# Products of zeros on TensorE ahead of some expert products of a two-sided transformer layer

## The diff under test

`keep_warm` runs n products of zeros, 256 columns wide in bf16, into a bank whose content nobody needs at that point. `warm_amid(c)` waits until the shared down product of chunk c-1 has been read out of `tb0` and then runs two such products. Eight run ahead of the first group of each mixture, and two ahead of the first products of eleven other groups (7, 8, 11 to 15, 18 to 21).

```diff
+            def keep_warm(bank, n):
+                for _ in range(n):
+                    pe.matmul(bank[:, 0:D], zero[:, 0:P // 2].bitcast(BF16), zero[:, 0:D // 2].bitcast(BF16), start=True, stop=True)
+
+            def warm_amid(c):
+                pe.wait_ge(q["x_added"], 2 * c)
+                keep_warm(tb0, 2)
...
             turn_expert(0)
             turn_expert(1)
+            keep_warm(rl1, 8)
             expert_in(0)
...
             turn_expert(8)
+            warm_amid(1)
             expert_in(7)
             expert_out(4)
             turn_expert(9)
+            warm_amid(1)
             expert_in(8)
...
             turn_expert(12)
+            warm_amid(2)
             expert_in(11)
             expert_out(8)
+            warm_amid(2)
             expert_in(12)
             turn_expert(13)
             expert_hidden(10)
             expert_out(9)
+            warm_amid(2)
             expert_in(13)
...
             expert_out(11)
+            warm_amid(2)
             expert_in(14)
             expert_out(12)
             expert_hidden(14)
             expert_out(13)
+            warm_amid(2)
             expert_in(15)
...
             turn_expert(16)
+            keep_warm(rl1, 8)
             expert_in(16)
...
             turn_expert(19)
+            warm_amid(5)
             expert_in(18)
             expert_hidden(17)
             turn_expert(20)
             expert_hidden(18)
+            warm_amid(5)
             expert_in(19)
             expert_out(17)
             expert_hidden(19)
             turn_expert(21)
+            warm_amid(5)
             expert_in(20)
             expert_out(18)
             turn_expert(22)
+            warm_amid(5)
             expert_in(21)
```

## The computation

```python
x = x + 0.5 * ffn(layernorm(x))
x = x + attn(layernorm(x))
x = x + 0.5 * ffn(layernorm(x))

def ffn(flat):                       # 64 experts, top 4, 32 slots per expert
    ...
    xg = flat[tok_table]
    g = einsum('ecd,efd->ecf', xg, gate_w)
    u = einsum('ecd,efd->ecf', xg, up_w)
    y = einsum('ecf,edf->ecd', silu(g) * u, down_w)
    out = zeros_like(flat).at[tok_table.reshape(-1)].add((y * w_table[..., None]).reshape(-1, d))
    ...                              # and two shared experts, for every token
```

## The kernel as it stood

| what | value |
|---|---|
| median of three runs (lowest, highest) | 998.89 us (996.34, 999.48) |
| profiled execution: time, span | 995.89 us, 994.2 us |
| TensorE busy | 929.2 us (93%) |
| VectorE, ScalarE, GpSimd busy | 764.8, 646.5, 645.0 us |
| mean granted clock of the profiled execution | 0.978 |
| granted clock, 65 to 70, 70 to 75, 75 to 80, 80 to 85 us | 0.97, 0.50, 0.50, 1.00 |
| granted clock, 90 to 95, 95 to 100 us | 0.86, 0.80 |
| granted clock, 120 to 125, 125 to 130, 130 to 135 us | 0.59, 0.73, 1.00 |
| granted clock, 900 to 905, 905 to 910, 910 to 915 us | 0.76, 0.56, 1.00 |
| granted clock, 935 to 940 us | 0.67 |

### Profiler output for the unedited kernel

One profiled execution on the slowest core, in us unless ns is written; L12 is line 12 of the kernel. 1 busy time (PEld: TensorE's weight loads), 2 busy tenths in 40 slices (PEclk: granted clock), 3 DMA queues, 4 the chain that ended last, 5 costly groups with the idle time before them and its releaser, 6 DMA issues.

```text
span 994.2 us, 18594 instructions
## 1 busy us (share of the span) xinstructions
PE 929.2 (93%) x5812; PEld 565.1 (57%) x5812; DVE 764.8 (77%) x2083; ACT 646.5 (65%) x1426; POOL 645.0 (65%) x613
## 2 busy tenths in 40 slices
PE   7988778999999999999999999999999999986887
PEld 4755466555555555555555555555555556664666
DVE  7953269998888888878888888888888889873247
ACT  6523425977787777877868778777786777533331
POOL 2455568987767768787686766867767556216532
PEclk9998999999999999999999999999999999988999
DMA  8977554567767679697884756746556474575547
GB/s 343 370 221 254 199 207 164 96 134 120 146 104 151 134 149 196 143 210 146 192 203 89 155 108 135 154 92 149 112 128 115 82 122 88 156 255 192 185 182 280
DMA packets 302979, 165.58 MB, mean 167 GB/s; under 512 B 278177, under 2 KB 285601, under 8 KB 300833
## 3 DMA queue, kind: packets, MB, share of 16 engines
q1 hardware_dynamic: 297696, 146.56, 61.7%
q0 software_dynamic: 3072, 9.44, 2.8%
q10 hardware_dynamic: 2112, 8.39, 2.1%
HBM read 68.93 MB, written 28.31 MB: 98 GB/s over the span
## 4 chain that ended last, share of the span: by engine, by line
PE 74%; DVE 11%; issue 4%; DMA 4%; POOL 3%; ACT 2%; another core or an unknown queue 1%; SPq 1%; ACTq 0%; DVEq 0%; POOLq 0%
PE b_o L110 5%; PE b_o L112 5%; PE b_o L111 5%; PE b_p L110 5%; PE b_s L112 5%; PE b_p L112 5%; PE b_s L110 5%; PE b_s L111 5%; PE b_p L111 5%; PE b_out L110 3%; PE b_out L112 3%; PE b_out L111 3%; PE b_v L110 2%; PE b_v L111 2%; PE b_v L112 2%
## 5 line engine op out<-in xcount | busy, mean ns | idle before, releaser
L2474 POOL TENSOR_TENSOR h<-pr,h 128x512 f16<-128x512 f32 x256 | 293.0, 1158 | 158.4 <-ACT h L1180 153.0
L1170 ACT ACTIVATE pr<-b_s,nmax,kappa 128x512 f32<-128x512 f32 x256 | 197.4, 774 | 40.0 <-DVE nmax L1928 35.3
L1925 DVE TENSOR_SCALAR_CACHE_REDUCE junk<-b_s 128x512 bf16<-128x512 f32 x256 | 175.2, 684 | 22.4 <-PE b_s L112 17.4
L1180 ACT ACTIVATE h<-pr 128x512 f16<-128x512 f32 x256 | 153.4, 626 | 1.3 <-DMA pT<-h 0.8
L1956 DVE SCALAR_TENSOR_TENSOR x<-b_out,rinv,x 128x256 f32<-128x256 f32 x256 | 111.4, 476 | 42.1 <-PE b_out L112 40.6
L110 PE MATMUL b_p<-xh,w 128*128 128x512 f16 x256 | 97.0, 379 | 3.6 <-DVE qT L1867 1.9
L110 PE MATMUL b_o<-pT,v 128*128 128x512 f16 x256 | 97.0, 379 | 2.3 <-DVE oT L1944 1.8
L110 PE MATMUL b_s<-kT,qT 128*128 128x512 f16 x256 | 97.0, 379 | 0.0
L111 PE MATMUL b_s<-kT,qT 128*128 128x512 f16 x256 | 97.0, 379 | 0.0
L112 PE MATMUL b_s<-kT,qT 128*128 128x512 f16 x256 | 97.0, 379 | 0.0
L112 PE MATMUL b_o<-pT,v 128*128 128x512 f16 x256 | 97.0, 379 | 0.0
(11 more groups left out here) (226 smaller groups left out, 2253.8 us busy)
## 6 DMA issues: line engine op xcount, KB each, us to landing
raw<-in_experts SPq DMA_DIRECT2D x32, 768.0 KB, 7.5
raw_cs<-in_heads SPq DMA_DIRECT2D x16, 1024.0 KB
zrows<-zero ACTq DMA_DIRECT2D x4, 2048.0 KB, 12.0
z<-zrows SPq DMA_DIRECT2D x16, 512.0 KB, 4.2
zrows<-zero SPq DMA_DIRECT2D x16, 512.0 KB, 4.0
zl<-zrows SPq DMA_DIRECT2D x16, 512.0 KB, 7.6
rows<-xn SPq DMA_DIRECT2D x8, 512.0 KB, 11.2
pT<-h SPq DMA_TRANSPOSE x256, 3.2
```

The costliest lines, as they stand in the source:

```text
L1170: act.activation(pr[n % 4][:], b_s[n % 3][:], ACT.Exp, bias=nmax[:, u % 2, i:i + 1], scale=kappa[:, s:s + 1], accum_out=rsum[:, u % 2, i:i ...
L1180: act.activation(h[n % 4][:, 0, :], pr[n % 4][:], ACT.Copy).then_inc(q["p_high"], 1)
L1925: dve.tensor_scalar(junk[n % 2][:], b_s[n % 3][:], 0.0, None, ALU.add, ALU.max, accum_out=peaks[:, n % 2:n % 2 + 1]).then_inc(q["peak_read ...
L2474: pool.tensor_tensor(h[n % 4][:, 1, :], pr[n % 4][:], h[n % 4][:, 0, :], ALU.subtract).then_inc(q["p_split"], 1)
```

## Expected

The prediction took TensorE, slowed to half clock behind waits, as usually the last link of the expert groups' chain of waits. It summed 998.9 + 3 (zeros on the path) - 6 (clock won) = 996 us, range 991 to 1001.5 us.

## On the chip

The edit hardly moved the run time (+0.33%).

| | before | with the change |
|---|---|---|
| median of 16 runs each | 997.33 us | 1000.69 us |
| lowest and highest | 994.94, 1001.44 us | 997.72, 1004.28 us |
| ratio to before, 95% interval | | 1.0033 (1.0020 to 1.0046) |
| profiled execution, span | 994.2 us | 997.3 us |
| mean granted clock of the profiled execution | 0.978 | 0.978 |

The change made the kernel slower by a third of a per cent. Run once more against the kernel before on another occasion (twelve runs), it was slower by 1.0045 (1.0023 to 1.0066). The forecast was 996 us, a gain of about 3 us; the time lies inside the stated range of 991 to 1001.5 us, but it is a loss.

A forecast was written before the change was run, and what follows sets the result against it.

The forecast's parts named there:

- The own time of the zeros: Both mixtures' expert groups: 38 products at 0.12 us cost 4.6 us, many in idle time, so about 3 us on the path.
- The gain from the clock: Expert groups behind waits: a held clock wins up to 9 us, about 2 us of it at 905 to 910 us; 6 counted.
- That faster groups would meet waits that set their pace: Expert groups: gathers, scatters and weight loads set the pace of faster groups, so 6 us counted instead of up to 9.
- The way to the other side: Clock falls in the same places; zeros delay each group's chain 0.2 us, the first ones' 0.9: about 1002 us; slower chance 0.20.

## Review

### Why the prediction was wrong

**The main cause.** Zeros that stand ahead of products that are ready to run push the chain of work back, and the clock falls nearly as often as before, so nothing pays for them. The number that shows it best: from the tenth expert group's first products to the sixteenth's (groups 9 to 15), a stretch at full clock with five pairs in it, the kernel before takes 17.20 us and the changed kernel 18.37 us in one trace and 18.35 us in another; with the pairs taken out and the eights left in it is 17.21 us, with the pairs alone 18.34 us. Over the whole kernel the pairs alone are slower by 1.0029 (1.0007 to 1.0052), and with all counts doubled the loss is 1.0058 (1.0032 to 1.0085), against 1.0033 and 1.0045 for the change itself in two measurements. The eights alone gave 1.0008 (0.9978 to 1.0038), which says neither that they cost nothing nor that they cost little.

**The own time of the zeros: right in the sum, not pair by pair.** The prediction took 0.12 us for each, 4.6 us for all 38, and about 3 us on the path. The trace has 0.11 us each, 4.2 us for all, and the measured loss is 3.4 us (1000.69 - 997.33) and 4.5 us (0.0045 of 998.3 us) the second time. In that stretch the five pairs fall out very unevenly, and in the same way in every trace:

| from one group's first products to another's | no pairs (three kernels) | the change (two traces) | pairs alone | counts doubled | 16 columns wide |
|---|---|---|---|---|---|
| 10 to 12 (two pairs) | 3.39, 3.40, 3.40 us | 3.38, 3.39 us | 3.38 us | 3.39 us | 3.43 us |
| 12 to 13 | 1.67, 1.67, 1.66 us | 1.94, 1.94 us | 1.94 us | 2.16 us | 1.75 us |
| 13 to 14 | 7.66, 7.65, 7.67 us | 7.76, 7.73 us | 7.73 us | 7.73 us | 7.74 us |
| 14 to 15 | 2.66, 2.66, 2.66 us | 3.47, 3.47 us | 3.47 us | 3.49 us | 2.81 us |

Two pairs fall into waits and cost nothing, as the prediction said many would. One costs its own time, and twice that when it is doubled; one costs less than 0.1 us. The last step loses 0.8 us, nearly four times a pair's own 0.22 us, and no more when the pairs are doubled: in the traces of the change 0.48 us of it come behind a wait of 0.54 us for ScalarE's copy of a down product, which the prediction's sum did not have. So the agreement of 1.17 us with ten times 0.11 us, and of the loss with the zeros' own time, is in part chance.

In the first trace of the changed kernel the loss builds up like this: 1.0 us behind at the first group's first products (65.51 us, before 64.48 us), 1.2 us at the tenth's, 2.4 us at the sixteenth's, 3.1 us at the end (997.3 against 994.2 us).

**The gain from the clock: wrong, and this is the step that failed.** The prediction counted 6 us won, because the zeros would hold the clock behind the waits. The mean granted clock of twelve runs of the changed kernel is 0.977, that of the kernel before 0.976 in the same call. Over the runs of the kernel before, 0.001 more clock goes with 0.64 us less time, so this is worth under 1 us. The zeros come ahead of the waits and the waits stay: at the start of the first mixture TensorE still sits idle for 3.17 us behind the first group (2.59 us before), and the clock is at 0.50 again at 70 to 75 us. In one trace it came back 5 us sooner, in the second trace of the same kernel it did not. Twenty products of zeros put inside that wait only moved the fall, to 72.5 us.

**That faster groups would meet waits that set their pace: open.** With 70 zeros put inside the waits in place of the change's 38, the clock is 1.00 at 120 to 130 us and 905 to 910 us, where before had 0.59, 0.73 and 0.56, and its mean rises from 0.976 to 0.983. The kernel takes 1.0019 (0.9998 to 1.0040) times the time before, so no gain came of it. From the second mixture's first products to the shared down product behind its sixth group its trace takes 15.73 us and that of before, with 6.8 us at half clock, 15.99 us, where the prediction gave the clock up to 2 us. But the two traces of the changed kernel take 14.87 us there at full clock and 16.99 us with 6.8 us at half clock, of which at least 1.1 us is a gather that ended later. Either the held clock gives hardly anything between waits, or the 70 zeros cost about as much as it gives; the runs don't tell the two apart.

**What was won early is lost at one wait.** In the first trace of the changed kernel the sixth group's first products start at 81.43 us, 0.76 us sooner than before. Then ScalarE, VectorE and TensorE stand still together, TensorE for 4.50 us:

```profile
93.31 0.28 ACT L1150 ACTIVATE ehT<-up 128x128 f32<-128x128 f32 x1 [2.62 <-remote]
93.38 0.29 DVE L1865 TENSOR_TENSOR ehid<-rl,esil 128x128 f32<-128x128 f32 x1 [4.95 <-issue]
...
93.73 0.45 PE L486 MATMUL up<-ident,ehid 128*128 128x128 f32 x1 [4.50 <-issue]
```

Before, the same instruction of TensorE started at 93.47 us. ScalarE's row says `remote`: what it waits for is a queue that the profile doesn't name. So 0.76 us ahead became 0.26 us behind, and the shared down product that follows ran longer at half clock (0.57 at 95 to 100 us, 0.80 before): 1.22 us behind. Over eight traces of this and the related kernels the instruction starts between 93.5 and 96.4 us, also in two traces of one kernel (93.73 and 95.18 us).

**The way to the other side was named.** The prediction's strongest rival, that the clock falls all the same and the zeros only delay each group's chain, came to about 1002 us; this is what happened, at 1000.7 and 1002.6 us. It had a chance of only 0.20, that of all times over 0.3% slower.

**What stays open.** What ends the waits near 68 and 93 us is a queue that the profile doesn't name. With any zeros ahead of the first group, narrow or wide, eight or sixteen, the second group starts 6.1 to 6.4 us behind the first gathered rows' transposes; without them it is 4.6 to 5.0 us. That is more than the narrow zeros' 0.2 us, so here something besides own time is at work. And the kernel with narrow zeros, at 1.0017 (0.9988 to 1.0045), leaves open how much of the whole loss is columns and how much the added instructions themselves.

### What to carry to other kernels

Work that only keeps TensorE's clock up can push back whatever is ready to run behind it. In this kernel 38 products of 0.11 us lost 3.4 to 4.5 us and brought almost no clock; even 70 of them inside waits, where they did raise the clock, brought no time. Two of five pairs cost nothing since they fell into a wait, and one cost nearly four times its own time through another engine: read each place from the trace, step by step, before you add the products up.

Before filling, ask too what the low clock costs. Twelve dense products took 5.49 us at half clock and 3.07 us at full clock. For small products between waits it isn't known here: one pair of traces says 0.3 us for 6.8 us at half clock, another up to 2 us. And compare many runs by time and mean clock together, since a single trace can show the clock back 5 us sooner by chance.

### What the runs showed of the hardware that was not expected

The kernel's time varies with the clock that a run happens to get, by more than the change moves it. Over 35 runs of the kernel before, the mean granted clock lies between 0.969 and 0.983 and the time between 993.14 and 1006.11 us; the eleven runs at 0.973 or lower take 1001.0 us in the mean, the eight at 0.979 or higher 994.2 us. In a kernel of 998 us, 0.001 of mean clock is 2.0 us at half clock, and goes with 0.66 us: an estimate of 0.33 us lost for each us at half clock, on the average over the kernel. The places of the half-clock stretches differ between two traces of one kernel, as at 75 to 80 us (0.96 and 0.50). The Trainium skill (TensorE: Matmul & The Clock Gate, What's actually happening) says of a kernel's start that the number of products that run at the low clock differs from run to run. The traces agree: of the 22 products of zeros (512 columns) at this kernel's start, the first 6 to 13 start 0.43 us apart, by trace, and the rest 0.22 us apart. And they show the same in the middle of a kernel.

The shared product ahead of the second mixture, unchanged code, shows a half-clock stretch on dense work. In the trace after:

```profile
898.77 0.79 PE L110 MATMUL gate<-xT,gw 128*128 128x512 f32 x1
899.36 0.63 PE L111 MATMUL gate<-xT,gw 128*128 128x512 f32 x1
...
903.63 0.63 PE L112 MATMUL up<-xT,uw 128*128 128x512 f32 x1
904.05 0.63 PE L464 MATMUL gate<-ident,xg 128*128 128x128 f32 x2
```

From the first start to the last end its twelve products take 903.63 + 0.63 - 898.77 = 5.49 us here; in the trace before they start at 896.66 us, the last of them at 899.33 us with 0.40 us, which is 3.07 us at full clock. Even this was mostly taken back: the kernel was 2.1 us behind at the start of this product, 3.2 us behind at the gathered rows after it (904.05 us, before 900.83 us) and 2.3 us behind at the next ones (907.13 us, before 904.82 us), since before waited for its gathers there.
